# A window-attention block with the first layer norm's scale and shift folded into the Q, K, V weights

## The chip, the core and the metric

The kernel runs on one core of one Trainium2 chip. The metric is the device time of one execution in microseconds (us). Times before are the median of three runs; the profile is of one further execution of the same program.

## What is computed

One transformer block on 8 images of 32x32 tokens with 384 channels, all in float32:

```python
h = layernorm(x, n1_w, n1_b)                 # (x - mean) * rsqrt(var + eps) * w + b
win = window_partition(h, 14)                # windows of 14x14 tokens, padded with zeros
qkv = win @ qkv_w + qkv_b                    # 384 -> 3 * 384; 12 heads of 32
attn = (q * scale) @ k.T + rel_h + rel_w     # relative positions, from q
x = x + (softmax(attn) @ v) @ proj_w + proj_b
x = x + gelu(layernorm(x, n2_w, n2_b) @ lin1_w + lin1_b) @ lin2_w + lin2_b
```

## The kernel before

There are three program blocks, each closed by a barrier over all engines: `setup`, `stage1` (layer norm 1 and attention, image by image) and `stage2` (projection, layer norm 2 and MLP, in 16 chunks of 512 tokens). Every engine has its own list of instructions in a fixed order written out by hand; semaphores join them.

A float32 value goes through TensorE as two parts in the format fp32r: a rounded "hi" and the rest, "lo", and each product is three matmuls (hi hi, hi lo, lo hi). So `Wqkv` and `hT` hold two halves each.

**Set-up.** SP loads three row blocks of `qkv_w` into tiles that stage 1 uses later (`P`, `V`, `TS`), then seven small tensors (`loads`, semaphore `s_c`), three fills (`s_f`), and the first image into `X`, for which it waits at the end (`s_i`). ScalarE rounds the weights to hi (L1004 to L1006, the K part times `SCALE`), then waits for the small tensors and scales two biases, rounds `RB`, and copies eight constant tiles into `Xs` and `Ks` (L1014, L1015). VectorE takes the lo parts. GpSimd clears `V` once the weights in it have been used.

**Stage 1, the turned blocks.** An image's `X` has ten tiles of rows (eight of 98, one of 112, one of 128). VectorE normalises them; `turn_x` then has TensorE transpose them by nine blocks L0 to L8 (three row groups of 392, 392 and 240 tokens, times three channel blocks), each into one of the two PSUM banks of `pa`. All uses of `pa` alternate between the two banks in a fixed order; `s_pa` says that a bank is full, `s_pf` that it is free again. ScalarE's `scale_x` applies weight and bias from the bank into the two-buffered SBUF tile `HF`, which frees the bank; VectorE's `split_h` rounds `HF` into `hT` hi (L652) and subtracts for lo (L654). ScalarE waits before block k until block k-2 has been split, since `HF` has two buffers.

**Where the blocks stand.** For the first image the nine blocks come one after the other ahead of everything (the prologue). For each later image (seven transitions) they lie in `second(i, 1)`, the second head pair of the image's middle group: TensorE issues L0, L1 behind step s=2 of the six steps of score columns and values, L2, L3, L4 behind s=3, L5, L6 behind s=4, L7, L8 behind s=5 (`LN_AT`). ScalarE has the matching `scale_x` between its exponentials; on VectorE `split_h` comes behind `divide` and `v_tiles`. The next use of `pa` behind L8 is `q0`, the new image's first Q projection, then `q1`; before q0 and q1 TensorE waits for the split of L5 and L8.

Elsewhere in stage 1 a group's position scores are stored to DRAM and read back skewed (SP and GpSimd queues), and TensorE turns what comes back (`turn_rel`, L282). Those transposes and the layer norm's (L226) use `pa` too. `q_k_lo`, `rel_out` already split other banks of `pa` directly from PSUM: ScalarE or VectorE writes hi, VectorE subtracts it from the bank (L685, L697).

Of the kernel before, what the change touches and what calls it, by code (L numbers as in the profile page):

```python
# [17 lines left out]
TOK = H * W  # L18
# [109 lines left out]
def stage1(nc, ctx, dram, t):  # L128
    def sem(name):
        return ctx.enter_context(nc.semaphore(name))  # L130
# [2 lines left out]
    s_bn, s_var, s_eps, s_rstd, s_xhat = (sem(k) for k in ("bn_stats", "variance", "var_eps", "rstd", "xhat"))  # L133
    s_pa = [sem("pa0_full"), sem("pa1_full")]
    s_pf = [sem("pa0_evacuated"), sem("pa1_evacuated")]
    s_hi, s_ht = sem("h_hi"), sem("h_split")
    s_tw, s_twp, s_rr, s_rrp = (sem(k) for k in ("t_windows_stored", "t_rest_stored", "rel_windows_read", "rel_rest_read"))
    s_rel = [sem(f"rel{z}_landed") for z in range(2)]
    s_qkh, s_rh = sem("q_k_hi"), sem("rel_hi")
# [8 lines left out]
    x, td, tw, rd = dram["x"], dram["td"], dram["tw"], dram["rd"]  # L148
    ao = dram["ao"].rearrange("(b h) p g t -> b p g h t", h=2)
    pa, ps, pt, po = t["pa"], t["ps"], t["pt"], t["po"]  # L150
    X, HF, hT = t["X"], t["HF"], t["hT"]
# [58 lines left out]
    def _(pe):  # L210
# [19 lines left out]
        def qkv_part(i, g, n, name, uses, k):  # L230
# [8 lines left out]
            if k == KB - 1:  # L239
                mm.then_inc(s_pa[use[0]], 1)  # L240

        def qkv(i, g, n, name, uses, between=None):

            if name[0] == "q":
                pe.wait_ge(s_ht, 9 * i + (6, 9)[int(name[1])])
            for k in range(KB):
                qkv_part(i, g, n, name, uses, k)
                if between:
                    between(k)
# [197 lines left out]
        start = Prologue()  # L447
        for k in range(9):
            turn_x(0, k, start)
        pe.wait_ge(s_ht, 9)  # L450
        for name in START_USES:
            if name[0] == "T":
                positions(0, int(name[1]), 4, start)
# [13 lines left out]
    def _(act):  # L467
# [2 lines left out]
            act.wait_ge(s_pa[bank], before + 1)  # L470
            return pa[:, bank]

        def scale_x(i, k, uses):

            c, b = k % 3, k // 3
            use = uses(3, f"L{k}")
            m = (4 * HALF, 4 * HALF, CUT)[b]
            bank = full(use)
            wait(act, s_ht, 9 * i + k - 1)
            act.activation(HF[:, k % 2, 0:m], bank[:, 0:m], ACT.Identity, bias=t["n1b"][:, c:c + 1],  # L480
                           scale=t["n1w"][:, c:c + 1]).then_inc(s_pf[use[0]], 1)

        def q_k(i, g, n, name, uses):

            c, D = int(name[1]), 3 * i + g
            if c == 0:
                for z in range(2):
                    wait(act, *((s_q[z], 32 * (D - 1)) if name[0] == "q" else (s_k[z], 64 * D)))
            dst, bias = (Q[:, D % 2], t["qkvb"]) if name[0] == "q" else (K, t["kbs"])
            act.activation(dst[:, 0, 512 * c:512 * c + 512], full(uses(n, name)), ACT.Identity,  # L490
                           bias=bias[:, g:g + 1]).then_inc(s_qkh, 1)

        def v_out(i, g, n, name, uses):
            c = int(name[1])
            use = uses(n, name)
            act.activation(VT[:, 512 * c:512 * c + 512], full(use)[:, :], ACT.Identity,
                           bias=t["qkvb"][:, 6 + g:7 + g]).then_inc(s_pf[use[0]], 1)

        def t_out(k, n, uses):

# [83 lines left out]
        def second(i, g, last, uses):  # L584
            n = 2 * g + 1
            norm = g == 1 and not last
            for u in range(NU):
                exps(i, n, u)
                if u == 1:
                    values_out(i, n - 1, 2)  # L590
                if u in (5, 9):
                    values_out(i, n, u // 4 - 1)
                if norm and u >= 5 and u % 2:
                    for k in range(LN_AT[u // 2 - 2], LN_AT[u // 2 - 1]):
                        scale_x(i + 1, k, uses)
# [10 lines left out]
        pads(0)  # L606
        pads(1)
        for k in range(9):
            scale_x(0, k, start)
        for name in START_USES:  # L610
            projected(0, 0, 4, name, start)
        image(0, False)
# [6 lines left out]
    def _(dve):  # L619
# [24 lines left out]
        def split_h(i, uses):  # L644


            for k in range(9):
                c, b = k % 3, k // 3
                m, at = (4 * HALF, 4 * HALF, CUT)[b], 4 * HALF * b
                use = uses(3, f"L{k}")  # L650
                dve.wait_ge(s_pf[use[0]], use[1] + 1)
                dve.tensor_copy(hT[:, 0, c, at:at + m], HF[:, k % 2, 0:m]).then_inc(s_hi, 1)  # L652
                dve.wait_ge(s_hi, 9 * i + k + 1)
                dve.tensor_tensor(hT[:, 1, c, at:at + m], HF[:, k % 2, 0:m], hT[:, 0, c, at:at + m].bitcast(F32),  # L654
                                  ALU.subtract).then_inc(s_ht, 1)
# [19 lines left out]
        def q_k_lo(i, g, n, name, uses):  # L675

            c, D = int(name[1]), 3 * i + g
            use = uses(n, name)
            at = slice(512 * c, 512 * c + 512)
            dst, bias = (Q[:, D % 2], t["qkvb"]) if name[0] == "q" else (K, t["kbs"])  # L680
# [287 lines left out]
def setup(nc, ctx, dram, t):  # L968

    s_c, s_f, s_z, s_b, s_p, s_h, s_i = (ctx.enter_context(nc.semaphore(k)) for k in (  # L970
        "consts", "filled", "cleared", "biases", "padding", "hi", "first_image"))
    s_w = [ctx.enter_context(nc.semaphore(f"qkv{k}_loaded")) for k in range(KB)]

    raw = [t["P"][:].rearrange("p a n -> p (a n)"), t["V"][:].rearrange("p a t h c -> p (a t h c)"),
           t["TS"][:]]
# [23 lines left out]

    @block.scalar  # L1000
    def _(act):
        for k in range(KB):
            act.wait_ge(s_w[k], 16)
            act.copy(t["Wqkv"][:, 0, k, 0:DIM], wq[k][:, 0:DIM])  # L1004
            act.mul(t["Wqkv"][:, 0, k, DIM:2 * DIM], wq[k][:, DIM:2 * DIM], SCALE)
            act.copy(t["Wqkv"][:, 0, k, 2 * DIM:], wq[k][:, 2 * DIM:]).then_inc(s_h, 1)  # L1006
        act.wait_ge(s_c, 16 * len(loads))
        act.mul(t["kbs"][:, :], t["qkvb"][:, G:2 * G], SCALE)
        act.mul(t["kbp2"][:, :], t["kbp"][:, :], SCALE).then_inc(s_b, 1)
        act.copy(t["RB"][:, 0], rel).then_inc(s_h, 1)  # L1010
        act.wait_ge(s_f, 16 * len(fills))
        for z in range(2):
            for e in range(2):
                act.copy(t["Xs"][:, z, e], t["AOn"][:, :])  # L1014
                act.copy(t["Ks"][:, 0, z, e], t["R"][:, :])  # L1015

    @block.vector
    def _(dve):
        dve.memset(t["R"][:], 0.0)
        dve.memset(t["AOn"][:], 0.0)  # L1020
        dve.memset(t["AOraw"][:], 0.0)
        dve.memset(t["Vp"][:], 1.0).then_inc(s_z, 1)
        for z in range(2):
            dve.wait_ge(s_z, 1)
            for e in range(2):
                dve.tensor_copy(t["Ks"][:, 1, z, e], t["AOraw"][:, 0])
        for k in range(KB):
            dve.wait_ge(s_h, k + 1)
            for m, scale in enumerate((1.0, SCALE, 1.0)):
                part = slice(m * DIM, m * DIM + DIM)  # L1030
                ins = dve.scalar_tensor_tensor(t["Wqkv"][:, 1, k, part], wq[k][:, part], scale,
                                               t["Wqkv"][:, 0, k, part].bitcast(F32), ALU.mult, ALU.subtract)
        ins.then_inc(s_z, 1)
        dve.wait_ge(s_h, KB + 1)
        dve.tensor_tensor(t["RB"][:, 1], rel, t["RB"][:, 0].bitcast(F32), ALU.subtract)
        dve.wait_ge(s_b, 1)
        dve.tensor_copy(t["kbph"][:, :], t["kbp2"][:, :]).then_inc(s_p, 1)
        dve.wait_ge(s_p, 1)
        dve.tensor_tensor(t["kbpl"][:, :], t["kbp2"][:, :], t["kbph"][:, :].bitcast(F32), ALU.subtract)
        dve.memset(t["po"][:], 0.0)  # L1040

    @block.gpsimd
    def _(pool):
        pool.memset(t["Mx"][:], 0.0)
        pool.memset(t["MV"][:], 1.0)
        pool.memset(t["minus_half"][:], -0.5)
# [437 lines left out]
```

## Time and profile before

| | us |
|---|---|
| median of three runs | 2270.99 |
| lowest and highest | 2264.22, 2281.66 |
| the profiled execution's own time | 2274.24 |
| its span, first to last instruction | 2272.3 |
| set-up ends, stage 1 begins | about 21.7 |
| first Q projection | 42.8 |
| stage 2 begins | about 1310 |
| mean granted TensorE clock, share of full speed | 0.963 |

1.9 us of the profiled execution lie outside its span. Engines in the rows: PE is TensorE's matmuls, PEld its weight loads, DVE VectorE, ACT ScalarE, POOL GpSimd, SP SyncE, SPq and POOLq their DMA queues. L226 is a line of the kernel.

### The profile page before, as it was taken

What the parts mean: (1) busy time and instruction counts of PE and PEld (TensorE: products, weight loads), DVE (VectorE), ACT (ScalarE), POOL (GpSimd) and SP (SyncE); (2) the same over time, 40 slices, a digit from 0 to 9 for tenths busy, and PEclk for the clock granted to TensorE, in tenths of its full rate; (3) what the DMA queues carried; (4) which work ended last, traced back from release to release, by engine and by line L of the source; (5) the groups of instructions that cost most, each with busy time, mean ns of one, the idle gap of its engine ahead of it and who ended that gap; (6) DMA issues with size and microseconds to landing.
All of it is one profiled execution on the core that took longest, in us unless ns stands there. A gap on an engine that the chain in (4) does not pass through costs nothing. (4 is left out here: it accounts for less than half of the span.)

```text
span 2272.3 us, 35343 instructions
## 1 busy us (share of the span) xinstructions
PE 2067.4 (91%) x13536; PEld 1738.8 (77%) x13536; DVE 1135.3 (50%) x2326; ACT 753.3 (33%) x1637; POOL 619.5 (27%) x965
## 2 busy tenths in 40 slices
PE   3799889989999999988998559999999999999999
PEld 2577667767777777767776449999999999999998
DVE  5364454554554645635544255545555555555553
ACT  4244435444454544443543221111111111111111
POOL 1433433434334343443333121111111111111110
PEclk9899989989999999998998669999999999999999
DMA  2665655756657666575565251111111111111000
GB/s 82 129 129 128 146 124 129 161 115 140 145 129 158 153 144 153 130 156 115 126 156 124 66 181 42 42 42 42 42 39 34 36 38 36 38 42 42 28 28 28
DMA packets 150988, 216.80 MB, mean 95 GB/s; under 512 B 79544, under 2 KB 110756, under 8 KB 150857
## 3 DMA queue, kind: packets, MB, share of 16 engines
q1 hardware_dynamic: 100728, 132.69, 22.0%
q0 software_dynamic: 50128, 82.34, 17.3%
q8 instruction: 84, 1.38, 0.2%
q14 instruction: 48, 0.39, 0.1%
HBM read 69.64 MB, written 46.79 MB: 51 GB/s over the span
## 5 line engine op out<-in xcount | busy, mean ns | idle before, releaser
L1167 PE MATMUL pY<-W,Hd 128*128 128x384 f32 x2304 | 408.7, 335 | 0.0
L1167 PEld LDWEIGHTS pY<-W,Hd 128*128 128x128 f32 x2304 | 399.9, 188 | 1.2
L1154 PE MATMUL pH<-h2T,W 128*128 128x512 f32 x1728 | 396.8, 391 | 3.7 <-DVE h2T L1259 3.7
L1154 PEld LDWEIGHTS pH<-h2T,W 128*128 128x128 f32 x1728 | 325.5, 189 | 71.2 <-issue 4.1
L237 PE MATMUL pa<-hT,Wqkv 128*128 128x512 f32 x1296 | 360.2, 406 | 2.1 <-DVE hT L654 1.6
L714 DVE TENSOR_REDUCE Mx<-ps 98x2 f32<-98x392 f32 (+2 forms) x576 | 277.1, 522 | 155.5 <-PE ps L302 126.5
L237 PEld LDWEIGHTS pa<-hT,Wqkv 128*128 128x128 f32 x1296 | 226.2, 192 | 41.7 <-issue 5.4
L1203 ACT ACTIVATE GH<-pH,lb 128x512 f32<-128x512 f32 x192 | 132.2, 689 | 374.5 <-PE pH L1154 368.0
L346 PE MATMUL pt<-Xs,Ks 128*98 128x196 f32 (+2 forms) x1920 | 245.8, 273 | 1.3 <-DMA Xs<-M 1.3
L346 PEld LDWEIGHTS pt<-Xs,Ks 128*98 128x98 f32 (+2 forms) x1920 | 209.8, 176 | 32.0 <-ACT P L532 17.1
L532 ACT ACTIVATE P<-pt 98x392 f32<-98x392 f32 x384 | 169.7, 491 | 165.8 <-PE pt L346 164.2
L372 PE MATMUL po<-P,V 98*33 98x196 f32 (+2 forms) x1920 | 199.3, 330 | 0.0
L302 PE MATMUL ps<-Ks,Xs 127*98 127x196 f32 x768 | 130.3, 273 | 52.4 <-DMA Xs<-RT 24.5
L302 PEld LDWEIGHTS ps<-Ks,Xs 127*98 127x98 f32 x768 | 97.7, 169 | 97.8 <-DVE Mx L714 62.5
L1267 DVE CAST Hd<-GH 128x512 fp32r<-128x512 f32 x192 | 102.5, 534 | 138.6 <-ACT GH L1203 138.6
L1305 POOL TENSOR_TENSOR X<-X,pb 128x384 f32<-128x384 f32 x64 | 80.2, 1284 | 315.4 <-DMA X<-in_x 291.7
L1196 ACT ACTIVATE GH<-pX,n2b,n2w 128x512 f32<-128x512 f32 x48 | 35.8, 776 | 367.7 <-PE pX L1145 356.6
L1269 DVE TENSOR_TENSOR Hd<-GH,Hd 128x512 fp32r<-128x512 f32 x192 | 152.5, 794 | 6.6
L1133 PE MATMUL pX<-Wp,A 128*128 128x384 f32 x576 | 107.7, 346 | 34.2 <-DMA lb<-in_lin_b 30.5
L1133 PEld LDWEIGHTS pX<-Wp,A 128*128 128x128 f32 x576 | 104.8, 196 | 34.8 <-DMA lb<-in_lin_b 30.7
L372 PEld LDWEIGHTS po<-P,V 98*33 98x33 f32 (+2 forms) x1920 | 92.9, 112 | 45.8 <-ACT P L532 1.2
L823 POOL DMA_DIRECT2D Ks<-K x96 | 54.0, 562 | 262.0 <-PE pt L346 209.9
(123 smaller groups left out, 2430.0 us busy)
## 6 DMA issues: line engine op xcount, KB each, us to landing
Xs<-Q SPq DMA_DIRECT2D x96, 256.0 KB, 6.4
Ks<-K POOLq DMA_DIRECT2D x96, 256.0 KB, 5.0
Xs<-RT SPq DMA_DIRECT2D x96, 224.0 KB
positions_windows<-TS SPq DMA_DIRECT2D x96, 165.4 KB
Ks<-K POOLq DMA_DIRECT2D x96, 128.0 KB, 6.3
AOn<-AOraw POOLq DMA_DIRECT2D x96, 128.0 KB, 6.3
R<-sums POOLq DMA_DIRECT2D x24, 512.0 KB, 8.7
heads_out<-AOn SPq DMA_DIRECT2D x24, 512.0 KB, 5.8
```

The source lines that it names most:

```text
L237: mm = pe.matmul(bank[:, :], Wqkv[:, a, k, col], hT[:, b, k, tok], start=(k == 0 and (a, b) == (0, 0)), stop=(k == KB - 1 and a == 1))
L302: mm = pe.matmul(ps[0:HALF, e, 196 * d:196 * d + 196], Qe[:, AT[2 * w + d]:AT[2 * w + d] + HALF], Ke[:, 196 * w:196 * w + 196], start=True ...
L346: mm = pe.matmul(bank[0:rows, at:at + nq], lhs, Xs[:, z, e, q0:q0 + nq], start=a == 0, stop=a == 1)
L372: mm = pe.matmul(bank[64 * e:64 * e + HD + 1, at:at + nq], vals(e), p[0:rows, p0:p0 + nq], start=k == 0 and kind != "own", stop=k == len(p ...
L532: act.activation(p[0:HALF, 0:392], bank[0:HALF, 0:392], ACT.Exp).then_inc(s_exp, 1)
L714: dve.tensor_reduce(dst, src, AX.X, ALU.max).then_inc(s_red, 1)
L1133: mm = pe.matmul(bank[:, 0:DIM], A[:, a, k, 128 * j:128 * j + 128], Wp[:, b, k, :], start=(k == 0 and (a, b) == (0, 0)), stop=(k == G - 1 ...
L1154: mm = pe.matmul(pH[:, m % 2], W1[:, a, k, 128 * m:128 * m + 128], hT[:, b, k], start=(k == 0 and (a, b) == (0, 0)), stop=(k == KB - 1 and ...
L1167: mm = pe.matmul(pY[:, j, 0:DIM], Hd[:, a, m, 128 * j:128 * j + 128], W2[:, b, m], start=(m == 0 and (a, b) == (0, 0)), stop=(m == FB - 1 ...
L1203: act.activation(GF[:, m % 2, :], pH[:, m % 2], ACT.Gelu, bias=t["lb1"][:, m:m + 1]).then_inc(s_gelu, 1)
L1267: dve.tensor_copy(Hd[:, 0, m], GF[:, m % 2]).then_inc(s_gh, 1)
L1269: dve.tensor_tensor(Hd[:, 1, m], GF[:, m % 2], Hd[:, 0, m].bitcast(F32), ALU.subtract).then_inc(s_gl, 1)
```

## The change

The layer norm's weight is multiplied into the rows of `qkv_w` during set-up, and its bias goes through the Q, K, V weights into a new bias `qkve`, by 27 float32 matmuls of one column on TensorE. The turned blocks are then the bare normalised values: ScalarE copies the bank as hi straight into `hT`, VectorE subtracts that from the same bank as lo, and it is VectorE's subtract that now frees the bank. `HF` and the semaphore `s_ht` are gone; TensorE's `whole` waits for a block's bank to be free where it waited for `s_ht`. The last three pieces of the diff are the set-up's: ScalarE, then VectorE behind the lo parts of the weights, GpSimd and the new TensorE part.

```diff
+        def whole(uses, k):
+            bank, before = uses(3, f"L{k}")
+            pe.wait_ge(s_pf[bank], before + 1)
...
-            if name[0] == "q":
-                pe.wait_ge(s_ht, 9 * i + (6, 9)[int(name[1])])
+            if name[0] == "q" and g == 0:
+                whole(uses, (5, 8)[int(name[1])])
...
-        def scale_x(i, k, uses):
+        def take_x(i, k, uses):
...
-            wait(act, s_ht, 9 * i + k - 1)
-            act.activation(HF[:, k % 2, 0:m], bank[:, 0:m], ACT.Identity, bias=t["n1b"][:, c:c + 1],
-                           scale=t["n1w"][:, c:c + 1]).then_inc(s_pf[use[0]], 1)
+            act.copy(hT[:, 0, c, at:at + m], bank[:, 0:m]).then_inc(s_hi, 1)
...
-                dve.wait_ge(s_pf[use[0]], use[1] + 1)
-                dve.tensor_copy(hT[:, 0, c, at:at + m], HF[:, k % 2, 0:m]).then_inc(s_hi, 1)
+                bank = full(use)
                 dve.wait_ge(s_hi, 9 * i + k + 1)
-                dve.tensor_tensor(hT[:, 1, c, at:at + m], HF[:, k % 2, 0:m], hT[:, 0, c, at:at + m].bitcast(F32),
-                                  ALU.subtract).then_inc(s_ht, 1)
+                dve.tensor_tensor(hT[:, 1, c, at:at + m], bank[:, 0:m], hT[:, 0, c, at:at + m].bitcast(F32),
+                                  ALU.subtract).then_inc(s_pf[use[0]], 1)
...
     def _(act):
+        act.wait_ge(s_c, 16 * len(loads))
+        act.mul(t["n1ws"][:, :], t["n1w"][:, :], SCALE).then_inc(s_n, 1)
+        act.wait_ge(s_n, 1)
         for k in range(KB):
             act.wait_ge(s_w[k], 16)
-            act.copy(t["Wqkv"][:, 0, k, 0:DIM], wq[k][:, 0:DIM])
-            act.mul(t["Wqkv"][:, 0, k, DIM:2 * DIM], wq[k][:, DIM:2 * DIM], SCALE)
-            act.copy(t["Wqkv"][:, 0, k, 2 * DIM:], wq[k][:, 2 * DIM:]).then_inc(s_h, 1)
-        act.wait_ge(s_c, 16 * len(loads))
-        act.mul(t["kbs"][:, :], t["qkvb"][:, G:2 * G], SCALE)
+            for m, by in enumerate(("n1w", "n1ws", "n1w")):
+                part = slice(m * DIM, m * DIM + DIM)
+                ins = act.mul(t["Wqkv"][:, 0, k, part], wq[k][:, part], t[by][:, k:k + 1])
+            ins.then_inc(s_h, 1)
...
         ins.then_inc(s_z, 1)
+        dve.wait_ge(s_e, 1)
+        dve.tensor_tensor(t["qkve"][:, :], t["pa"][:, 0, 0:9], t["qkvb"][:, :], ALU.add).then_inc(s_p, 1)
+        dve.wait_ge(s_p, 1)
+        dve.tensor_scalar(t["kbs"][:, :], t["qkve"][:, G:2 * G], SCALE, None, ALU.mult)
...
         pool.wait_ge(s_z, 2)
+        pool.wait_ge(s_e, 1)
         pool.memset(t["V"][:], 1.0)
+    @block.tensor
+    def _(pe):
+        pe.wait_ge(s_c, 16 * len(loads))
+        for k in range(KB):
+            pe.wait_ge(s_w[k], 16)
+        for n in range(9):
+            for k in range(KB):
+                mm = pe.matmul(t["pa"][:, 0, n:n + 1], wq[k][:, 128 * n:128 * n + 128], t["n1b"][:, k:k + 1],
+                               start=k == 0, stop=k == KB - 1)
+        mm.then_inc(s_e, 1)
```

## Rows read from the trace of the kernel before

**Rows 1.** The page: busy time, share of the span, instructions.
```profile
PE 2067.4 (91%) x13536; PEld 1738.8 (77%) x13536; DVE 1135.3 (50%) x2326; ACT 753.3 (33%) x1637; POOL 619.5 (27%) x965
```

**Rows 2.** Stretches between transitions: start:end, length, busy time by engine, clock, DMA.
```profile
641.00:786.00 145.00, 137.25 (x1093) 106.92 (x1094) 79.08 (x181) 69.94 (x172) 57.86 (x101) 1.00 0.67 147
933.00:1090.00 157.00, 142.39 (x1094) 110.97 (x1093) 78.95 (x181) 70.00 (x172) 57.69 (x101) 0.95 0.61 135
```

**Rows 3.** Waits of SP's queue in the set-up: total us, times, longest.
```profile
SPq L1389 <- DMA X<-in_x: 4.2, 1, 4.2
```

**Rows 4.** Timeline of the set-up: start us, us, engine, line.
```profile
4.67 0.51 ACT L1004 CAST Wqkv<-P 128x384 fp32r<-128x384 f32 x1 [2.64 <-DMA P<-in_qkv_w]
5.09 0.52 ACT L1005 ACTIVATE Wqkv<-P 128x384 fp32r<-128x384 f32 x1
...
7.39 9.67 SPq L997 DMA_DIRECT2D X<-in_x  x12
...
10.17 0.20 ACT L1008 ACTIVATE kbs<-qkvb 128x3 f32<-128x3 f32 x1 [1.30 <-DMA n1b<-in_n1b]
...
11.73 1.04 ACT L1014 CAST Xs<-AOn 128x1024 fp32r<-128x1024 f32 x1 [0.99 <-DMA Vp<-in_qkv_b]
...
12.39 1.75 POOL L1049 MEMSET V<- 128x1980 f32 x1 [11.38 <-DVE Wqkv L1031]
...
14.58 0.91 DVE L1040 MEMSET po<- 128x1024 f32 x1 [0.21 <-issue]
...
18.36 1.04 ACT L1015 CAST Ks<-R 128x1024 fp32r<-128x1024 f32 x1
21.71 1.45 ACT L522 ACTIVATE Kp<-padc,kbph 128x180 fp32r<-128x180 f32 x4 [2.31 <-PEq L1389]
```

**Rows 5.** Timeline of the prologue's blocks.
```profile
33.65 1.27 PEld L226 LDWEIGHTS pa<-ident,X 98*128 98x128 f32 x8 [33.65 <-DVE X L640]
...
34.61 1.33 ACT L480 ACTIVATE HF<-pa,n1b,n1w 128x392 f32<-128x392 f32 x2 [11.45 <-PE pa L226]
...
42.81 2.21 PEld L237 LDWEIGHTS pa<-hT,Wqkv 128*128 128x128 f32 x6 [2.00 <-DVE hT L654]
```

**Rows 6.** Groups by line and shape, 43 to 1245 us: count, busy us, mean ns, idle before.
```profile
L372 PE MATMUL po<-P,V 98*33 98x196 f32 x1472 | 162.1, 342 | 0.0
...
L548 ACT COPY AOraw<-po 128x392 f32<-128x392 f32 x92 | 45.1, 491 | 10.7 <-PE po L372 10.7
...
L480 ACT ACTIVATE HF<-pa,n1b,n1w 128x392 f32<-128x392 f32 x42 | 27.9, 682 | 10.8 <-PE pa L226 6.8 <-DVE hT L654 4.0
L697 DVE TENSOR_TENSOR RT<-pa,RT 112x392 fp32r<-112x392 f32 x48 | 27.2, 566 | 1.6
...
L652 DVE CAST hT<-HF 128x392 fp32r<-128x392 f32 x42 | 15.6, 371 | 16.6 <-ACT HF L480 16.6
...
L697 DVE TENSOR_TENSOR RT<-pa,RT 112x240 fp32r<-112x240 f32 x24 | 9.8, 408 | 0.8
```

**Rows 7.** Timeline of the last of seven transitions.
```profile
1092.42 1.25 ACT L480 ACTIVATE HF<-pa,n1b,n1w 128x392 f32<-128x392 f32 x2 [0.55 <-PE pa L226]
...
1093.15 0.56 PE L226 MATMUL pa<-ident,X 98*128 98x98 f32 x4 [0.43 <-ACT HF L480]
...
1098.23 0.99 ACT L480 ACTIVATE HF<-pa,n1b,n1w 128x240 f32<-128x240 f32 x2 [0.40 <-PE pa L226]
...
1098.93 4.46 PE L237 MATMUL pa<-hT,Wqkv 128*128 128x512 f32 x18
```

**Rows 8.** Timeline of the first transition: GpSimd's DMA issue beside VectorE's rounding of L2.
```profile
173.48 0.73 POOL L812 DMA_DIRECT2D Dn<-AOraw  x1
173.87 0.53 DVE L652 CAST hT<-HF 128x392 fp32r<-128x392 f32 x1 [1.03 <-ACT HF L480]
```

**Rows 9.** Who TensorE waited for in stage 1: total us, times, longest.
```profile
PE pa L282 <- issue: 30.8, 7, 8.0
...
PE pa L226 <- ACT HF L480: 3.0, 7, 0.4
```

More of the change, by code:

```diff
@@ L135, in stage1 @@
     s_pf = [sem("pa0_evacuated"), sem("pa1_evacuated")]
-    s_hi, s_ht = sem("h_hi"), sem("h_split")
+    s_hi = sem("h_hi")
     s_tw, s_twp, s_rr, s_rrp = (sem(k) for k in ("t_windows_stored", "t_rest_stored", "rel_windows_read", "rel_rest_read"))
@@ L150, in stage1 @@
     pa, ps, pt, po = t["pa"], t["ps"], t["pt"], t["po"]
-    X, HF, hT = t["X"], t["HF"], t["hT"]
+    X, hT = t["X"], t["hT"]
     Q, K, VT, TS = t["Q"], t["K"], t["VT"], t["TS"]
@@ L449, in _ @@
             turn_x(0, k, start)
-        pe.wait_ge(s_ht, 9)
         for name in START_USES:
@@ L471, in full @@
             return pa[:, bank]
-        def scale_x(i, k, uses):
+        def take_x(i, k, uses):
             c, b = k % 3, k // 3
             use = uses(3, f"L{k}")
-            m = (4 * HALF, 4 * HALF, CUT)[b]
+            m, at = (4 * HALF, 4 * HALF, CUT)[b], 4 * HALF * b
             bank = full(use)
-            wait(act, s_ht, 9 * i + k - 1)
-            act.activation(HF[:, k % 2, 0:m], bank[:, 0:m], ACT.Identity, bias=t["n1b"][:, c:c + 1],
-                           scale=t["n1w"][:, c:c + 1]).then_inc(s_pf[use[0]], 1)
+            act.copy(hT[:, 0, c, at:at + m], bank[:, 0:m]).then_inc(s_hi, 1)
         def q_k(i, g, n, name, uses):
@@ L488, in q_k @@
                     wait(act, *((s_q[z], 32 * (D - 1)) if name[0] == "q" else (s_k[z], 64 * D)))
-            dst, bias = (Q[:, D % 2], t["qkvb"]) if name[0] == "q" else (K, t["kbs"])
+            dst, bias = (Q[:, D % 2], t["qkve"]) if name[0] == "q" else (K, t["kbs"])
             act.activation(dst[:, 0, 512 * c:512 * c + 512], full(uses(n, name)), ACT.Identity,
@@ L496, in v_out @@
             act.activation(VT[:, 512 * c:512 * c + 512], full(use)[:, :], ACT.Identity,
-                           bias=t["qkvb"][:, 6 + g:7 + g]).then_inc(s_pf[use[0]], 1)
+                           bias=t["qkve"][:, 6 + g:7 + g]).then_inc(s_pf[use[0]], 1)
         def t_out(k, n, uses):
@@ L594, in second @@
                     for k in range(LN_AT[u // 2 - 2], LN_AT[u // 2 - 1]):
-                        scale_x(i + 1, k, uses)
+                        take_x(i + 1, k, uses)
             values_out(i, n, 2)
@@ L608, in _ @@
         for k in range(9):
-            scale_x(0, k, start)
+            take_x(0, k, start)
         for name in START_USES:
@@ L679, in q_k_lo @@
             at = slice(512 * c, 512 * c + 512)
-            dst, bias = (Q[:, D % 2], t["qkvb"]) if name[0] == "q" else (K, t["kbs"])
+            dst, bias = (Q[:, D % 2], t["qkve"]) if name[0] == "q" else (K, t["kbs"])
             if c == 0:
@@ L972, in setup @@
     s_w = [ctx.enter_context(nc.semaphore(f"qkv{k}_loaded")) for k in range(KB)]
+    s_n, s_e = (ctx.enter_context(nc.semaphore(k)) for k in ("norm_scaled", "bias_products"))
     raw = [t["P"][:].rearrange("p a n -> p (a n)"), t["V"][:].rearrange("p a t h c -> p (a t h c)"),
@@ L1028, in _ @@
             dve.wait_ge(s_h, k + 1)
-            for m, scale in enumerate((1.0, SCALE, 1.0)):
+            for m, by in enumerate(("n1w", "n1ws", "n1w")):
                 part = slice(m * DIM, m * DIM + DIM)
-                ins = dve.scalar_tensor_tensor(t["Wqkv"][:, 1, k, part], wq[k][:, part], scale,
+                ins = dve.scalar_tensor_tensor(t["Wqkv"][:, 1, k, part], wq[k][:, part], t[by][:, k:k + 1],
                                                t["Wqkv"][:, 0, k, part].bitcast(F32), ALU.mult, ALU.subtract)
         ins.then_inc(s_z, 1)
+        dve.wait_ge(s_e, 1)
+        dve.tensor_tensor(t["qkve"][:, :], t["pa"][:, 0, 0:9], t["qkvb"][:, :], ALU.add).then_inc(s_p, 1)
+        dve.wait_ge(s_p, 1)
+        dve.tensor_scalar(t["kbs"][:, :], t["qkve"][:, G:2 * G], SCALE, None, ALU.mult)
         dve.wait_ge(s_h, KB + 1)
@@ L1037, in _ @@
         dve.tensor_copy(t["kbph"][:, :], t["kbp2"][:, :]).then_inc(s_p, 1)
-        dve.wait_ge(s_p, 1)
+        dve.wait_ge(s_p, 2)
         dve.tensor_tensor(t["kbpl"][:, :], t["kbp2"][:, :], t["kbph"][:, :].bitcast(F32), ALU.subtract)
@@ L1373, in window_attention_block @@
                 ("Wqkv", [128, 2, KB, 3 * DIM], F32R), ("RB", [128, 2, TROW], F32R),
-                ("ident", [128, 128], F32), ("qkvb", [128, 9], F32), ("kbs", [128, G], F32), ("kbp", [128, NH], F32),
+                ("ident", [128, 128], F32), ("qkvb", [128, 9], F32), ("qkve", [128, 9], F32), ("kbs", [128, G], F32), ("n1ws", [128, KB], F32), ("kbp", [128, NH], F32),
                 ("kbp2", [128, NH], F32), ("n1w", [128, KB], F32), ("n1b", [128, KB], F32),
@@ L1378, in window_attention_block @@
                 ("pause", [1, 8], F32),
-                ("HF", [128, 2, 4 * HALF], F32), ("hT", [128, 2, KB, TOK], F32R),
+                ("hT", [128, 2, KB, TOK], F32R),
                 ("Q", [128, 2, 2, TOK], F32R), ("K", [128, 2, TOK], F32R), ("RT", [128, 2, TOK], F32R), ("VT", [128, TOK], F32), ("TS", [128, NT * TROW], F32),
```

## The prediction

> **What bounds the kernel now.** I read the page's busy shares first: TensorE is busy 91% of the span, VectorE 50%, ScalarE 33% [rows 1]. So time is lost or won where TensorE waits, or where it hasn't started; work taken off VectorE or ScalarE counts only where TensorE was waiting for it. The change touches nothing behind stage 1's last layer norm, so the MLP half is left aside, and three places remain: the set-up, the first image's nine turned blocks (the prologue), and seven transitions. In the set-up's timeline the reader should look for who is last before the barrier: ScalarE's last copy starts at 18.36 and ends at 19.40, while SP's last load is issued by 7.39 + 9.67 = 17.06 and SP then waits 4.2 us for it, to 21.26; stage 1 starts at 21.71 [rows 3, 4]. So the first image's load ends the set-up, ScalarE has 1.86 us to spare, and the barrier costs 0.45. In the transitions, look at what TensorE's transposes wait for: once in each of the seven, 0.43 us for ScalarE, at L4, the third block of a step with two banks [rows 7, 9]. TensorE's large waits of stage 1 lie elsewhere: 30.8 us in seven pieces of up to 8.0 at the position scores that come back from DRAM (a wait for two DMA semaphores, hence "issue") [rows 9]. An image with one of 8.0 us lasts 157 us at a mean clock of 0.95, one with none 145 us at 1.00 [rows 2]. They come and go between images, so they probably make much of the 17.4 us between the three runs, too. 1% (22.7 us) is about what a measurement of this kernel can tell from no change.
>
> **What is taken away.** 72 roundings on VectorE, 0.371 each for the large blocks [rows 6], at most 27 us, and 0.682 - 0.491 = 0.19 us on ScalarE per large block, since a plain copy of 392 from PSUM takes 0.491 [rows 6]. In the transitions I cost both at nothing: VectorE sits idle for ScalarE before a rounding (16.6 us in all [rows 6]), and its next work behind the blocks, q0's lo part, waits for TensorE anyway. If that cover were gone it would be a gain, not a cost.
>
> **Transitions.** ScalarE starts L2 at 1092.42; its pass ends after 0.682 at 1093.10, and L4's transposes start at 1093.15, so one hand-over is 0.05 [rows 6, 7]. After: copy 0.491, hand-over, subtract from PSUM 0.566 (the same shape and operands stand in the rows as L697), hand-over: 1092.42 + 0.491 + 0.05 + 0.566 + 0.05 = 1093.58. TensorE waits 0.43 longer. Behind L4 in its queue stand the score columns of step 4; ScalarE's exponentials wait for those. L2, L3 and L5 to L8 find a bank turned a step earlier, some 3 us, and need only copy, subtract and hand-overs, 1.16: no wait. The other new place is q0, which takes L7's bank. ScalarE starts L7 at 1098.23; a copy of 240 is about 0.491 x 408/566 = 0.35 (scaled as the subtract scales [rows 6]), the subtract 0.408, two hand-overs 0.10: free at 1099.09, where q0 started at 1098.93 [rows 7]: 0.16. q1 comes a whole projection later and waits for nothing. The rest of TensorE's queue stands behind q0, so nothing hides this. Sum: 7 x (0.43 + 0.16) = 4.1 us. The bounds are 0, if a later DMA wait takes the delay up, and 7 x (0.43 + 2 x 0.62) = 11.7, if two more blocks in each wait for one subtract and hand-over.
>
> **Set-up, ScalarE.** It now waits for the seven small loads before the weights, not behind them. They have landed at 10.17, where it started on the weights at 4.67 [rows 4]. Then one short pass and a semaphore to itself (start of the weights about 10.45), nine passes of 384: before they came 0.42 apart (4.67 to 5.09 [rows 4]); a scale that is read per partition adds about half of the 0.19 that scale and bias cost above, so 0.51 apart, to 15.05; two short passes (kbp2, RB), 0.4 in all, to 15.45; eight copies as before, 18.36 + 1.04 - 11.73 = 7.67 [rows 4], to 23.1. That is 1.86 us behind the load's end of 21.26: cost 1.9. If the per-partition scale costs nothing it is 1.1.
>
> **Set-up, TensorE.** This trace has no float32 matmul of one column. The code issues 16 matmuls for the values per head pair in windows, and 1,472 in 46 pairs are 32 each [rows 6]: a float32 matmul runs as two, so 27 become 54. TensorE has been idle, and weight loads then come 1.27 / 8 = 0.16 apart in the prologue behind a 98-column transpose, and 2.21 / 6 = 0.37 apart behind 512 columns [rows 5]. I take 0.16, nearest in columns: 54 x 0.16 = 8.6, so the bias products stand at 18.8. Behind them wait VectorE's tail, with the last clearing of 0.91, and GpSimd's clearing of `V`, 1.75 [rows 4]. If VectorE's new scaling of `kbs` waits for GpSimd's pass, the tail is about 1.75 + 0.91 and some 0.8 of short ones, 3.5: to 22.3, still under ScalarE's 23.1. So nothing is added; at 0.37 apart the products end at 30.2, the set-up at 33.7, and the whole set-up would cost 12.4 in place of 1.9.
>
> **Prologue.** Here VectorE's two passes set the pace before. After, a bank's cycle does: transposes to ScalarE's start 34.61 - 33.65 = 0.96 [rows 5], copy 0.491, subtract 0.566, two hand-overs: 2.12 for two blocks. A 240 block takes about 0.55 + 0.35 + 0.41 + 0.10 = 1.4. L1 starts 0.64 behind L0 (half of 1.27 [rows 5]) at 34.29, so L7 starts at 40.65 and its bank is free at 42.05; q0 needs no more, where before it waited for all nine, to 42.81 [rows 5]. Gain about 0.7, between a gain of 1 and a loss of 1 (if each large cycle is 0.5 longer). q1 needs L8, some 0.8 later, beside q0's nine matmuls.
>
> **Sum.** 4.1 + 1.9 - 0.7 = 5.3 us. Against the profiled execution, 2274.24 (span 2272.3 and 1.9 outside it): 2279.5. That execution lies 3.25 above the median of 2270.99, so the median becomes 2276.3.
>
> **A rule weighed.** While GpSimd issued a DMA from 173.48 to 174.21, a rounding that started at 173.87 took 0.53 in place of 0.37; the issue took 0.73 [rows 6, 8]. The Trainium skill ("SBUF — State Buffer", Who interferes with whom) says that a VectorE copy or cast in a two-port mode and a GpSimd operation exclude each other, and whoever comes second waits; a subtract with one operand in PSUM is free of that. The row agrees, with VectorE as the one that waits. By that rule the change also frees GpSimd from 27 us of possible exclusion, which would make its DMAs earlier; that is the second rival.
>
> **Rivals.**
> 1. *The added waits are taken up.* A TensorE that comes 0.6 us later waits less at a late transfer. Against: the transfer chain starts from TensorE's own position scores, so it shifts along. Only 1.9 - 0.7 stay: 2272.2.
> 2. *Faster: the DMA waits go.* With no rounding in GpSimd's way, the returned position scores are there in time. Per us waited, an image loses (157 - 145) / 8.0 = 1.5 [rows 2, 9]; all 30.8 would be worth 46: 2230. Against: GpSimd's issue was not the one held up [rows 8], and the blocks don't lie beside the waits. It decides over 1% if more than 19 us of those waits vanish.
> 3. *Slower: every block from L2 on waits for its bank.* VectorE's subtract is now between two uses of each bank. If TensorE returns to a bank sooner than 1.16 us after ScalarE took it up, seven blocks cost 0.62 each, 4.3 per transition, 30.2 in all, in place of 4.1: 2302. For it: all uses share two banks, and L4 waits already. The Trainium skill ("PSUM — Partial Sum Buffer", Summary: rules for kernel authors) speaks for it: "Evacuate promptly". Against: between the pairs lie eight matmuls of columns and eight of values.
> 4. *TensorE's products end the set-up*, at 0.37 each: 2276.3 + 10.5 = 2286.8.
>
> **How the numbers follow.** Forecast 0.70; rival 1 0.10; rival 2 0.06; rival 3 0.08; rival 4 0.06. The time is the forecast's, 2276.3. The range goes from rival 1 less the 9 us that single runs lie off the median, 2263, to rival 4 with half of that, 2291; the two large rivals are left out. Faster by over 1%: 0.05 (most of rival 2). Slower: 0.08 (rival 3). Within: 0.87.
>
> **What would show it.** Right: in each transition L4's transposes wait for VectorE, near 0.86 us, and q0 some 0.2; the set-up's barrier falls near 23.5, with ScalarE's copies last; the first projection comes near 44 us, as the set-up's 1.9 less 0.7 is carried; VectorE's busy time falls by about 27 us; the MLP half is as long as before. Wrong: transposes other than L4 that wait for VectorE (rival 3); a one-column matmul or GpSimd's clearing last before the barrier (rival 4); fewer or shorter waits for the returned position scores (rival 2). The forecast fails most easily if the number of those waits changes for reasons of the transfers alone, at about 12 us each.

## The result, and the profile after

The changed kernel's median is 2289.22 us in 16 runs (2266.49 to 2317.36), that of the kernel before 2269.43 in 16 (2247.79 to 2284.85). The ratio is 1.0092, with an interval of 1.0063 to 1.0122: the changed kernel is slower by 0.9%, some 21 us, within the 1% of the forecast and at four times its +5.3. Runs of one kernel scatter by 11 to 20 us (standard deviation); the ratios are taken over runs within 1.5% of a kernel's fastest, a bound that cuts each kernel at another place, so below the means of all runs stand beside them, with their standard errors: here +21.7 ± 4.4. Two later samples of the same two kernels gave +16.6 ± 3.9 and +13.5 ± 4.3; over all three it is +17.7 ± 2.6.

The profiled execution of the changed kernel took 2305.93 us (span 2303.9), 17 above its median; where its time lies is read from stretches, not from its total. The page's first rows, against [rows 1]:

```profile
PE 2091.9 (91%) x13590; PEld 1759.2 (76%) x13590; DVE 1113.2 (48%) x2256; ACT 745.3 (32%) x1637; POOL 619.8 (27%) x965
```

VectorE lost 22 us of work and 70 instructions, ScalarE 8, and TensorE gained the 54 products of the set-up. As an average this looks like a gain.

**Set-up.** Its timeline after, to be held against [rows 4] (start, duration, engine, line; in brackets the idle time before and what ended it):

```profile
10.08 0.20 ACT L1004 ACTIVATE n1ws<-n1w 128x3 f32<-128x3 f32 x1 [8.04 <-DMA n1b<-in_n1b]
10.10 0.50 PEld L1066 LDWEIGHTS pa<-n1b,P 128*128 128x128 f32 x2 [10.10 <-DMA n1b<-in_n1b]
...
21.21 0.56 PE L1066 MATMUL pa<-n1b,TS 128*128 128x1 f32 x2
21.82 0.17 DVE L1038 TENSOR_TENSOR qkve<-pa,qkvb 128x9 f32<-128x9 f32 x1 [4.99 <-PE pa L1066]
21.87 1.04 ACT L1018 CAST Ks<-R 128x1024 fp32r<-128x1024 f32 x1
21.91 1.75 POOL L1057 MEMSET V<- 128x1980 f32 x1 [20.89 <-PE pa L1066]
22.02 1.66 DVE L1040 TENSOR_SCALAR kbs<-qkve 128x3 f32<-128x3 f32 x1
22.10 1.58 DVE L1042 TENSOR_TENSOR RB<-VT,RB 128x216 fp32r<-128x216 f32 x1
22.39 1.30 DVE L1044 CAST kbph<-kbp 128x12 fp32r<-128x12 f32 x1
...
24.11 0.91 DVE L1047 MEMSET po<- 128x1024 f32 x1 [0.21 <-issue]
25.30 1.11 ACT L523 ACTIVATE Kp<-padc,kbph 128x180 fp32r<-128x180 f32 x3 [2.39 <-PEq L1408]
```

Look at who is last. ScalarE's copies end at 21.87 + 1.04 = 22.91. The products run from 10.10 to 21.77, 54 of them 0.216 apart, and then come VectorE's tail and its clearing of `po`, to 25.02. Three small passes of VectorE (22.02, 22.10, 22.39) all end at 23.68 or 23.69, where GpSimd's clearing of `V` ends (21.91 + 1.75 = 23.66): a pass over 3 columns took 1.66 us. The Trainium skill ("SBUF — State Buffer", Who interferes with whom) calls the port pair shared by VectorE and GpSimd an exclusive lock; these rows agree with it. Stage 1 starts at 25.30 instead of 21.71: **+3.6 us**.

**Prologue**, against [rows 5]:

```profile
37.24 1.27 PEld L226 LDWEIGHTS pa<-ident,X 98*128 98x128 f32 x8 [15.55 <-DVE X L641]
...
39.40 1.27 PEld L226 LDWEIGHTS pa<-ident,X 98*128 98x128 f32 x8 [0.90 <-DVE hT L654]
...
41.01 0.49 ACT L482 CAST hT<-pa 128x392 fp32r<-128x392 f32 x1 [0.17 <-PE pa L226]
41.38 1.04 DVE L654 TENSOR_TENSOR hT<-pa,hT 128x392 fp32r<-128x392 f32 x2 [1.38 <-ACT hT L482]
42.00 1.27 PEld L226 LDWEIGHTS pa<-ident,X 98*128 98x128 f32 x8 [1.32 <-DVE hT L654]
...
46.50 1.78 PEld L237 LDWEIGHTS pa<-hT,Wqkv 128*128 128x128 f32 x5 [0.43 <-DVE hT L654]
```

From the first transpose to q0 it takes 9.26 us, before 9.16: **+0.1**. Two blocks' cycle is 2.16 (37.24 to 39.40), then once 2.60.

**Transitions.** The fourth of the seven, to be held against [rows 7]:

```profile
785.97 0.87 ACT L482 CAST hT<-pa 128x392 fp32r<-128x392 f32 x2 [0.73 <-PE pa L226]
...
786.56 1.04 DVE L654 TENSOR_TENSOR hT<-pa,hT 128x392 fp32r<-128x392 f32 x2 [1.43 <-ACT hT L482]
787.18 0.56 PE L226 MATMUL pa<-ident,X 98*128 98x98 f32 x4 [0.91 <-DVE hT L654]
...
792.25 0.62 ACT L482 CAST hT<-pa 128x240 fp32r<-128x240 f32 x2 [0.87 <-PE pa L226]
...
792.72 0.72 DVE L654 TENSOR_TENSOR hT<-pa,hT 128x240 fp32r<-128x240 f32 x2 [1.30 <-ACT hT L482]
...
793.27 3.04 PE L237 MATMUL pa<-hT,Wqkv 128*128 128x512 f32 x12 [0.31 <-DVE hT L654]
```

L4's transposes now wait 0.91 for VectorE's subtract, where they waited 0.43 for ScalarE, and q0 waits 0.31 where it waited for nothing. From the head pair's first V transpose to q0 this transition takes 13.56, before 12.76: +0.80, seven times **+5.6**. TensorE's waits from 43 us to the end of stage 1, against [rows 9] (total us, times, longest):

```profile
PE pa L286 <- issue: 36.0, 12, 5.4
PE ps L306 <- DMA Xs<-RT: 28.6, 9, 12.1
...
PE pa L226 <- DVE hT L654: 7.3, 9, 0.9
...
PE pa L237 <- DVE hT L654: 2.1, 7, 0.3
```

Seven times 0.91 and two last ones of the prologue make the 7.3; no other transposes wait for the split. (L1's transposes wait 0.37 for a copy of V in each transition, 2.6 in all, before as after.)

These three add to **9.3 us**. The MLP half is the same, from its first matmul to the end 2303.90 - 1352.92 = 950.98, before 2272.3 - 1320.89 = 951.41. So what these two profiles hold beyond 9.3 lies in stage 1, outside the places that the change touches. There the rows to look at are the waits for returned position scores (36.0 us in 12 pieces; before 30.8 in 7) and for `Xs<-RT` (28.6 us; before 24.5), and the clock behind them. Two rows of the stretch from 48 us to the MLP's first matmul, before and then after (stretch, length, busy time by engine, mean granted clock, DMA share, GB/s):

```profile
48.00:1320.88 1272.88, 1129.57 (x8691) 878.54 (x8690) 620.08 (x1404) 554.20 (x1355) 452.55 (x794) 0.94 0.60 135
```

```profile
48.00:1352.92 1304.92, 1146.54 (x8704) 890.82 (x8702) 600.08 (x1341) 547.83 (x1356) 453.06 (x794) 0.94 0.59 132
```

TensorE's idle time there is 1304.92 - 1146.54 = 158.4, before 143.3: 15 more. The two kinds of waits for transfers make 5.2 + 4.1 of it, and the split's waits at L4 and q0 most of the rest (0.48 + 0.31 in each transition). Its busy time is longer by another 17 for the same matmuls. The granted clock says why. Around one of the waits, in short stretches of the same view:

```profile
866.00:872.00 6.00, 5.74 (x53) 3.89 (x51) 0.75 (x1) 4.31 (x11) 3.77 (x7) 1.00 0.50 97
872.00:876.00 4.00, 1.57 (x9) 1.60 (x10) 0.56 (x1) 0.00 (x0) 0.00 (x0) 0.72 0.27 96
876.00:880.00 4.00, 4.00 (x23) 2.88 (x22) 1.29 (x4) 1.15 (x3) 0.00 (x0) 0.50 0.07 29
880.00:884.00 4.00, 4.00 (x25) 3.08 (x25) 1.26 (x4) 2.13 (x8) 2.15 (x4) 0.50 0.36 59
884.00:888.00 4.00, 4.00 (x28) 2.72 (x28) 1.10 (x1) 2.19 (x6) 0.00 (x0) 0.57 0.89 243
888.00:892.00 4.00, 4.00 (x40) 3.28 (x42) 2.50 (x10) 2.10 (x5) 1.71 (x3) 1.00 0.94 192
```

and what TensorE did there:

```profile
870.88 0.86 PE L376 MATMUL po<-P,V 98*33 98x196 f32 x8
874.43 0.87 PE L286 MATMUL pa<-ident,TS 98*112 98x98 f32 x4 [2.70 <-issue]
```

Behind a wait of 2.70 us the granted clock is at 0.50, 1.2 GHz, for some 13 us, in which TensorE is busy all the time and gets through 23 to 28 matmuls in 4 us, where the next 4 us at 1.00 have 40. Their shapes differ somewhat; the same eight matmuls of `pt` (128x196) took 1.67 us at 882.74 and 0.97 at 888.75. Added up in steps of 2 us by the granted clock, half-clock time between 48 us and the end of stage 1 is 113 us before and 137 after. The Trainium skill ("TensorE: Matmul & The Clock Gate", What's actually happening) says that the throttled state is the default and activity releases it; the rows agree, as the fall comes behind idle time.

### The profile page after: what moved, and what is told of

Read it like the earlier page. It is cut to its first block and busy times, and to the rows that moved or that the text cites. A ratio compares the mean times of both kernels' runs of the same rounds, so it can differ in the third digit from the quotient of the medians.

```text
span 2303.9 us, 35355 instructions
## 1 busy us (share of the span) xinstructions
PE 2091.9 (91%) x13590; PEld 1759.2 (76%) x13590; DVE 1113.2 (48%) x2256; ACT 745.3 (32%) x1637; POOL 619.8 (27%) x965
## 5 line engine op out<-in xcount | busy, mean ns | idle before, releaser
L306 PE MATMUL ps<-Ks,Xs 127*98 127x196 f32 x768 | 131.2, 275 | 56.6 <-DMA Xs<-RT 28.6
```

Source lines behind the costliest of these rows:

```text
L306: mm = pe.matmul(ps[0:HALF, e, 196 * d:196 * d + 196], Qe[:, AT[2 * w + d]:AT[2 * w + d] + HALF], Ke[:, 196 * w:196 * w + 196], start=True ...
```

## The experiments

After the traces two theories stood. By one, the nine microseconds of the three steps are all that the change does, and the rest is the scatter of the transfers, or waits that those delays bring about. By the other, the places of the tiles cost the rest: the new small tiles and the missing `HF` move `X` by 96 bytes and `hT`, `Q`, `K`, `RT`, `TS`, `Xs`, `Ks`, `P`, `AOraw`, `AOn` and `R` by 3,040, from 32 to 0 modulo 64, and many of the moved tiles are ends of transfers. The expectations name the theories by letters: A, the places cost the rest; A2, places and split cost it together; B, the split's delays bring about more waits for scores; C at first the set-up, and later, as rival C, that the places cost nothing; D, only the three steps are due to the change. All differences below are means of all runs against the kernel before on the same chip; ± is one standard error. "Scores" are TensorE's waits for returned position scores in the run's profile (the row of `pa` that ends with "issue").

| kernel | runs | difference, us | ratio (interval) | scores: times, us |
|---|---|---|---|---|
| `e1_both_old_places` | 12 | +7.8 ± 5.1 | 1.000 (0.9959 to 1.004) | 7, 21.4 |
| `e2_new_places` | 12 | +1.3 ± 3.9 | 1.004 (1.0007 to 1.0073) | 10, 27.8 |
| `e3_folded_only` | 7 | +0.5 ± 7.2 | 0.9899 (0.981 to 0.9988) | 8, 25.5 |
| `e4_split_only` | 12 | +11.6 ± 4.6 | 1.0048 (1.0005 to 1.0091) | 2, 6.0 |
| `e5_after_again` | 12 | +16.6 ± 3.9 | 1.0081 (1.0045 to 1.0118) | 13, 33.9 |
| `e6_both_old_places_again` | 10 | +12.2 ± 4.1 | 1.0066 (1.0022 to 1.011) | 6, 18.0 |
| `e7_spread` | 12 | +6.6 ± 5.4 | 1.0008 (0.996 to 1.0056) | 11, 28.2 |
| `e8_spread_early` | 12 | +6.3 ± 6.0 | 0.9999 (0.9959 to 1.004) | 10, 28.3 |
| `e9_spread_early_old_places` | 12 | +1.0 ± 4.3 | 0.9977 (0.9938 to 1.0016) | 9, 25.0 |
| `e10_after_third` | 12 | +13.5 ± 4.3 | 1.0059 (1.0023 to 1.0095) | 14, 43.6 |
| `e11_both_old_places_third` | 12 | +6.2 ± 4.9 | 1.0017 (0.9972 to 1.0061) | 10, 32.8 |
| `e12_new_places_again` | 12 | +4.4 ± 4.7 | 0.9998 (0.9953 to 1.0044) | 11, 35.0 |

**1. The whole change at the old places.** `HF` is allocated and not used, the new small tiles go to the end, so that every tile of stage 1 lies where it lay before.

```diff
-  ("qkve", [128, 9], F32), ("kbs", [128, G], F32), ("n1ws", [128, KB], F32), ("kbp", [128, NH], F32),
+  ("kbs", [128, G], F32), ("kbp", [128, NH], F32),
...
+  ("HF", [128, 2, 4 * HALF], F32),
...
-  ("R", [128, TOK], F32)):
+  ("R", [128, TOK], F32), ("qkve", [128, 9], F32), ("n1ws", [128, KB], F32)):
```

> The whole change, but every tile of stage 1 at the SBUF address that it had before (HF stays allocated, unused; the two new small tiles stand at the end). Read from the traces of before and after, the set-up is 3.6 us longer, the prologue 0.1, the seven transitions 0.8 each: 9.3 in all, where 20.9 was measured. Theory A (the rest is the tiles' new places, which make transfers land later): 9 us above before. Theory B (the rest comes from the split, whose delays make TensorE wait more often for the returned position scores): 21 above. Theory C (the rest comes from the set-up): 21 above.

> The whole change with all of stage 1's tiles at their old addresses, once more; it was 7.7 above before (standard error 4.9). Theories D and A2: 9 above before; by D the same as the run of the changed kernel beside it, by A2 12 below that.

> The whole change with the tiles of stage 1 at their old places, a third time. Theory A: +9 to +11 us over the kernel before, 8 to 10 under the changed kernel of this same call. Rival C (the places cost nothing): the same as the changed kernel, within 5 us.

Over the three samples, 34 runs: +8.5 ± 2.8, which agrees with the 9.3 of the traces. The waits of the second sample:

```profile
PE ps L306 <- DMA Xs<-RT: 33.1, 11, 13.4
...
PE pa L286 <- issue: 18.0, 6, 4.2
...
PE pa L226 <- DVE hT L654: 7.3, 9, 0.9
```

The transposes' 7.3 us in 9 are the same to the tenth in all six profiles of this code, at either place; only the waits for transfers differ.

**2. The kernel before at the new places.** The same tiles moved the other way, nothing else.

> The kernel before, with its tiles at the addresses that they have after the change (two empty small tiles, HF at the end), nothing else. Theory A: 12 us slower than before, with the waits for returned scores longer. Theories B and C: as before, 0.

> The kernel before with its tiles at the changed kernel's places, a second time. Theory A: +8 to +10 us. Rival C: 0, as the +1.3 us (standard error 3.9) of its first run said. A third possibility, that the places cost only together with the new split of the blocks, gives 0 here and 8 to 10 us between the two kernels before this one.

Over 24 runs: +2.8 ± 3.0. The first profile shows more and shorter waits for scores than [rows 9], with a lower sum, and for `Xs<-RT` 23.4 us where the kernel before had 24.5:

```profile
PE pa L282 <- issue: 27.8, 10, 4.9
...
PE ps L302 <- DMA Xs<-RT: 23.4, 9, 8.3
```

So it isn't likely that the places alone cost 8 to 10 us, which lies 1.7 to 2.4 standard errors off; nothing at all would fit better.

**3. Parts.** The fold in the set-up with the blocks still going through `HF`, and the split from PSUM with the set-up of before, which leaves the layer norm's weight and bias out of the computation; both at the old places. The first kernel, in `take_x` and `split_h`:

```diff
+            act.copy(HF[:, k % 2, 0:m], bank[:, 0:m]).then_inc(s_pf[use[0]], 1)
...
+                dve.tensor_copy(hT[:, 0, c, at:at + m], HF[:, k % 2, 0:m]).then_inc(s_hi, 1)
```

The second kernel against the changed one (VectorE's part, the bias products and GpSimd's wait go back likewise):

```diff
-            for m, by in enumerate(("n1w", "n1ws", "n1w")):
-                part = slice(m * DIM, m * DIM + DIM)
-                ins = act.mul(t["Wqkv"][:, 0, k, part], wq[k][:, part], t[by][:, k:k + 1])
-            ins.then_inc(s_h, 1)
+            act.copy(t["Wqkv"][:, 0, k, 0:DIM], wq[k][:, 0:DIM])
+            act.mul(t["Wqkv"][:, 0, k, DIM:2 * DIM], wq[k][:, DIM:2 * DIM], SCALE)
+            act.copy(t["Wqkv"][:, 0, k, 2 * DIM:], wq[k][:, 2 * DIM:]).then_inc(s_h, 1)
```

> Weight and bias folded in the set-up, the blocks by the old route (ScalarE copies into HF without weight and bias, VectorE rounds and subtracts), old addresses. Set-up +3.6; ScalarE's pass 0.19 shorter, so L4's wait falls from 0.43 to 0.24, 7 x 0.19 = 1.3 back. Theories A and B: 2.3 above before. Theory C: 14 above.

> The set-up of before and the new split from PSUM, old addresses; the layer norm's weight and bias are left out of the computation. Transitions 7 x 0.8, prologue 0.1. Theories A and C: 5.7 above before. Theory B: 17 above.

The fold alone gave +0.5 ± 7.2 in seven runs, too wide to tell 4 from 0 (its ratio, 0.9899, rests on three of them); its trace shows the set-up's cost all the same, as VectorE's first pass on a turned block starts at 38.71, in the changed kernel at 38.78 and in the kernel before at 35.32. The split alone gave +11.6 ± 4.6, with the transitions' waits in its trace (6.4 us at the transposes, 2.7 at q0); its profiled execution was at the same time one of the shortest of all, span 2247.8, as it met two waits for scores. That one profile and the mean of 12 runs point opposite ways is the scatter in one line: a single profile tells what a step costs, not which kernel is faster.

**4. The changed kernel again.**

> The changed kernel once more, on the same chip as the next. First it was 21.7 us above before by the means of all runs (16 each, standard error 4.4); the sum read from the traces (set-up 3.6, prologue 0.1, transitions 5.6) is 9.3. Theory D (only the sum is due to the change; the rest of the 21.7 is chance in the transfers' waits): 9 above before, with an error of some 5. Theory A2 (new places and split together cost the rest): 21 above.

> The changed kernel a third time, for its mean beside the next kernel on one chip. Theory A: +17 to +21 us over the kernel before. The steps that the traces show sum to 9.3 us; a mean under +12 would say that they are all there is.

The +17.7 ± 2.6 of above. It is 9.2 ± 3.5 over the same kernel at the old places. Part of that comes from the first sample, +21.7, which is the one that raised the question: in the two samples where both kernels ran side by side on one chip, the difference is 4.4 ± 4.8 and 7.3 ± 5.5, and the two later samples alone put the changed kernel at +15.0 ± 2.9, between theories A and D.

**5. The blocks spread, and an early set-up.** If the second use of a bank waits for VectorE, the remedy is to leave time between two uses: L0 behind step 2, L1 in the middle of step 3 and L2, L3 behind it, L4 in the middle of step 4 and L5, L6 behind it, L7 ahead of the values of step 5, L8 behind them. The second kernel also loads `n1w` and `n1b` right behind the weights, on a semaphore of their own, and lets VectorE add the products last. The third has this at the old places.

```diff
-LN_AT = (0, 2, 5, 7, 9)
+LN_END = {5: (0,), 7: (2, 3), 9: (5, 6), 11: (8,)}
+LN_MID = {6: 1, 8: 4}
...
+                if norm and 2 * s in LN_MID:
+                    turn_x(i + 1, LN_MID[2 * s], uses)
...
+        for dst, src in norm:
+            sp.dma_start(dst, src).then_inc(s_l, 16)
...
-        pe.wait_ge(s_c, 16 * len(loads))
+        pe.wait_ge(s_l, 32)
```

> The changed kernel with the turned blocks spread over more places of a step, so that each finds its bank free: L0 behind step 2; L1 between the columns of step 3, L2 and L3 behind it; L4 between the columns of step 4, L5 and L6 behind; L7 ahead of the values of step 5, L8 behind. TensorE should no longer wait at L1 (0.37 before and after), L4 (0.91) and q0 (0.31): 1.6 per transition, 11 in seven, against the changed kernel; set-up as there. If VectorE's passes only move the wait elsewhere, it is as the changed kernel.

> As the last one, and in the set-up the norm's weight and bias are loaded right behind the weights, ScalarE and TensorE wait for these two alone, and VectorE adds the bias products behind its other work. TensorE's 54 products of 0.213 start near 7.7 in place of 10.1 and end near 19.3, VectorE's and GpSimd's tail near 21.2, as the image's load: the set-up 3.5 shorter than the changed kernel's. With the transitions 14.5 below the changed kernel, some 5 below before. If something else ends the set-up, 11 below the changed kernel.

> The spread blocks and the early set-up together, with all tiles of stage 1 at the places that they had before the change. Theory A (the places of the tiles cost the rest, about 8 to 10 us): the kernel comes to the kernel before or below, -4 to +1 us in the means of all runs, and TensorE waits for returned position scores at most 8 times. Rival C (only the set-up and the transitions cost, the places nothing): as the same kernel at the new places, +6 by its mean, within the 6 us of that mean's standard error.

The spread kernel's waits:

```profile
PE pa L287 <- issue: 28.2, 11, 5.3
...
PE pa L227 <- DVE hT L659: 5.8, 16, 0.6
```

q0 waits for nothing any more, and L4's one wait of 0.9 has become two of up to 0.6: 5.8 us where there were 7.3 + 2.1. So spreading takes 3.6 us away, not the 11 that were expected. By the means, the first two kernels are 9.9 ± 6.0 and 10.3 ± 6.5 below the changed kernel measured beside them, too wide to tell that from the traces' 3.6 and some 7. The early set-up, from the second kernel's timeline:

```profile
7.87 0.50 PEld L1076 LDWEIGHTS pa<-n1b,P 128*128 128x128 f32 x2 [7.87 <-DMA n1b<-in_n1b]
...
18.99 0.57 PE L1076 MATMUL pa<-n1b,TS 128*128 128x1 f32 x2
19.59 0.17 DVE L1055 TENSOR_TENSOR qkve<-pa,qkvb 128x9 f32<-128x9 f32 x1 [3.20 <-PE pa L1076]
...
19.68 1.75 POOL L1067 MEMSET V<- 128x1980 f32 x1 [18.67 <-PE pa L1076]
19.80 1.66 DVE L1057 TENSOR_SCALAR kbs<-qkve 128x3 f32<-128x3 f32 x1
21.95 1.45 ACT L528 ACTIVATE Kp<-padc,kbph 128x180 fp32r<-128x180 f32 x4 [1.27 <-PEq L1418]
```

The products start and end 2.2 us earlier, only the locked pass of 1.66 is left behind them, and stage 1 starts at 21.95: 3.35 of the 3.6 are won back. Together, at the old places, the mean is +1.0 ± 4.3, 12.4 ± 4.9 below the changed kernel measured beside it; TensorE waited 9 times for scores, where theory A allowed 8. So most of the set-up's cost and part of the transitions' can be taken out of the change; what is left can't be told from the kernel before, and isn't shown to be faster. The difference between old and new places of this kernel, 5.3 ± 7.4, tells nothing by itself.

**What the waits cost.** From ten profiles (the kernels before and after, and the first eight of the table), 60 stretches from one transition to the next were set side by side: their lengths (144 to 167 us) follow TensorE's idle time in them (8 to 20 us) as 130.6 + 1.81 x idle, with 0.86 of the variance. On average a us of waiting goes with 1.8 of length, as half-clock time comes behind many of the waits. And in all 14 profiles the stretch from 48 us to the MLP, 1249 to 1309 us long, is 1073 to 1084 when TensorE's idle time and half of its half-clock time (counted to the end of stage 1) are taken off: of 60 us of variation these two leave 11.

## Why the prediction was right and where it was wrong

**The outcome** held: slower by less than 1%, inside the range. The size did not: +17.7 ± 2.6 against +5.3. All three terms of the sum came out low, two of them (set-up and prologue) by a step that failed, and something was left out of it. That the time lies inside the range owes something to luck: the range reached up to rival 4's price for the products, while two thirds of what was measured beyond the forecast (8.4 of 12.4 us) came from elsewhere, from waits that the sum put at zero change.

**Set-up, TensorE: wrong.** "Nothing is added" was the step that failed. The products came 0.216 apart, where 0.16 was taken from transposes of 98 columns [rows 5]; they ended at 21.77 instead of 18.8. The tail behind them was sized well, 25.02 - 21.77 = 3.25 against 3.5, lock included. The set-up ended by rival 4's mechanism, at a price between the two that were weighed: +3.6 in place of +1.9 (and of 12.4); the first projection came at 46.50, forecast near 44. ScalarE's chain, the term in the sum, ended at 22.91, forecast 23.1, and so had become cover. The choice of 0.16 was weakest where it mattered: 0.05 us each, 54 times, in a place where the margin was 0.8. The Trainium skill ("FP8 and Floating Point Precision", TensorE Precision Notes) says that true float32 takes four passes through the array; the trace shows two records per product and doesn't part them further.

**Transitions: mechanism right, hand-overs mis-sized.** L4 waits 0.91 (forecast 0.86), q0 0.31 (forecast near 0.2), and nothing else waits for the split, which refutes rival 3. The forecast gave every hand-over 0.05. At L4 it is 0.10 from ScalarE's copy to VectorE's subtract (785.97 + 0.49 to 786.56) and 0.05 from VectorE to TensorE; at q0 it is 0.10 and, from the subtract's end (792.72 + 0.41) to q0's first matmul, 0.14. That makes 0.80 a transition where 0.59 stood: 5.6 in place of 4.1. They cost their own length and no more: the stretch 780 to 796 with its waits ran at a granted clock of 1.00. Rival 1, that later waits take them up, would leave 3.7 of the 9.3; the +8.5 ± 2.8 of the kernels at the old places speaks against it, at under two standard errors.

**Prologue: wrong by 0.8.** The cycle of 2.12 was right (2.16), but L2's subtract started 0.52 us after its copy had ended (40.36 + 0.49 to 41.38), in each profile of the changed kernel, and q0 came a little later than worked out. The kernels with the early set-up don't show that pause and take 8.83 from first transpose to q0, a gain of 0.3, not 0.7. The kernel with the split alone has a pause of the same length a block later (38.06 + 0.49 to 39.08), so the new set-up by itself isn't its cause. What VectorE waited for there is open.

**VectorE's 27 us** were 22: the 240-column roundings take 0.28, not 0.371, which leaves 48 x 0.371 + 24 x 0.28 = 24.5; where the other 2.4 went is open. That they gain nothing fits every trace, as none of the three steps became shorter by them; rival 2 falls, as the changed kernel's waits for scores were more, not fewer.

**What the sum left out.** The forecast named the number of waits for returned scores as its weakest place, and put them at zero change. The remainder of the means, 17.7 - 9.3 = 8.4 ± 2.6 us (5.7 ± 2.9 by the two later samples alone), is most likely there, since in the profiled executions what varies is TensorE's idle time and the half-clock time: a wait costs itself and the half-clock time behind it (1.8 per us in the 60 stretches; the prediction read 1.5 for it from one pair of images [rows 2]). Why the changed kernel has more of them isn't settled. For the places of the tiles: it is 9.2 ± 3.5 us slower than the same code at the old places, which cost just the 9.3 of the steps; and the seven profiles at the new places have 10 to 14 waits for scores, the seven at the old ones 2 to 10. Against: side by side on one chip the differences are 4.4 ± 4.8 and 7.3 ± 5.5; TensorE's other wait for a transfer, `Xs<-RT`, goes the other way, 23.4 to 33.6 us at the new places and 24.5 to 36.3 at the old; moving the tiles of the kernel before cost it +2.8 ± 3.0 in 24 runs, with 10 and 11 such waits, and the transfers of the scores land as fast in either place (median 5.3 us for the larger store to DRAM, 2.8 for the most frequent load back, before as after; for the part in SP's queue the profile gives no median). That the places cost only together with the later blocks would fit most of this, and so would a cost of 5 us in every kernel, with some luck; the later samples by themselves don't rule out that they cost nothing. For single executions it is shown that waits and the slow clock behind them make the difference; that they make the 8.4 us of the means is argued from this, and why there should be more of them stays open.

## What to carry to other kernels

Work put into a set-up is not free because it is done once: it has its own chain to a barrier, here 54 float32 products and a VectorE pass held up behind them, and it is worth loading its inputs first. An engine relieved of 22 us gains nothing when it wasn't waited for, while the 0.6 us by which a buffer comes free later is paid wherever its next user comes back sooner than that: here at two places of each transition, 0.48 and 0.31 us, while its other blocks wait no longer than before. And before a difference of less than 1% is put down to an edit, see whether waits for transfers, with the slow clock behind them, vary by as much from run to run; read the steps from the trace and the verdict from many runs.

## What the runs showed of the hardware

A wait of 2.70 us (to 874.43 in the changed kernel) was followed by some 13 us at half clock, so that it cost about 9, an estimate from the wait and half of the 13. Waits of like length didn't all cost as much: one of 2.73 (to 412.91) was followed by half clock only from 413.0 to 416.4, and behind one of 2.28 (to 257.43) the granted clock stayed at 1.00, as it did from 780 to 796 with the transition's waits of 0.9 and 0.3. A float32 product of one column with a 128 x 128 weight cost two records, 0.216 apart at a granted clock of 1.00, where a transpose's weight load took 0.16 [rows 5]. Two VectorE passes, on `RB` and `kbph`, took 0.38 and 0.17 in the kernel with the early set-up, where they stand ahead of GpSimd's clearing of `V`, and 1.58 and 1.30 beside it, where they stand behind the held pass on `kbs`. A hand-over from ScalarE to VectorE took 0.10, one from VectorE to TensorE 0.05 ahead of a transpose and 0.14 ahead of q0's first matmul.
